# Two attention blocks on 4 x 256 x 32 x 32: first loads on one queue, a symmetric gram matrix, the last sum in three parts, new engine orders

## The diff under test

**First loads.** SP loads batch 0 of x in two DMAs of 512 KB, then wk and wq (in another layout of the rows, the same for both and for bq), wo, wv, wd and the rest, with no wait between them. ACT's queue keeps only gn_w, gn_b and bq: gn_w and gn_b come as four rows of 128 words, and a new PE step `VT` turns them. `bn.0` stands ahead of `hb` on DVE, and `HX` behind `VAR.0` on PE.

**First chain split.** A is made in two halves, `AH` and `A`. `qb` and `bb` move from DVE to ACT, `x0n.0.1` from DVE to POOL. The bias product `BG` goes to `sum_ps` and is scaled by DVE's `gb`, on which `hG.0.0` and `W` wait.

**Gram matrix.** `ATT` leaves out the block of high by high parts below the diagonal: the 8 matmuls of the second half of the channels have 384 columns instead of 512. `AT` takes the missing block from the turned one and now waits for `sA`. `sA` is two DVE instructions and `aA` three, where each was one.

**Last sum.** `O2.3.1` is made in three parts one behind the other: half of the channels, then two parts of 256 pixels of the other half, the last in a score slot (`TL`). DVE reads that by `foTL`, and SP stores it.

**Orders.** All five tables are written anew. `MEAN.1` goes from behind `SV` to behind `V.0.1`, and `FD.0.0` from behind `O0.0.1` to behind `S2.0.3`.

```diff
-    HX MEAN.0 BG VAR.0 WO TG A B G.0.0 W S0.0.0 SV MEAN.1 S0.0.1 S0.0.2 S0.0.3 G.0.1 V.0.1 VAR.1 S0.0.4 S0.0.5 V.0.0
-    S0.0.6 S0.0.7 O0.0.0x2 MX.0 O0.0.0x3 G.1.0 O0.0.0x3 S0.1.0 S0.1.1 S0.1.2 S0.1.3 O0.0.1x8 FD.0.0 V.1.0 G.1.1
-    FBC.0 V.1.1 ATT.0 O0.1.0x1 S2.0.0 O0.1.0x1 AT.0 O0.1.0x1 S2.0.1 O0.1.0x1 S2.0.2 O0.1.0x1 FD.0.1 S2.0.3 O0.1.0x3
-    ET.0 S0.1.4 S0.1.5 S0.1.6 S0.1.7 O2.0.0x1 S2.0.4 O2.0.0x4 S2.0.5 O2.0.0x2 G.2.0 O2.0.0x1 S2.0.6 O2.0.0x2 S0.2.0
...
-    O2.2.1x3 ET.3 O2.2.1x2 FD.3.1 S2.3.6 O2.3.0x1 S2.3.7 O2.3.0x9 O2.3.1x10
...
+    VT MEAN.0 BG VAR.0 HX AH WO TG A B G.0.0 W S0.0.0 SV S0.0.1 S0.0.2 S0.0.3 G.0.1 V.0.1 MEAN.1 V.0.0 VAR.1 S0.0.4
+    S0.0.5 S0.0.6 S0.0.7 O0.0.0x5 MX.0 G.1.0 O0.0.0x3 S0.1.0 S0.1.1 S0.1.2 S0.1.3 O0.0.1x8 V.1.0 G.1.1 FBC.0 V.1.1
+    ATT.0 O0.1.0x1 S2.0.0 O0.1.0x1 S2.0.1 AT.0 O0.1.0x2 S2.0.2 O0.1.0x1 S2.0.3 FD.0.0 O0.1.0x1 S0.1.4 ET.0 S0.1.5
+    O0.1.0x2 S0.1.6 S0.1.7 O2.0.0x2 FD.0.1 O2.0.0x2 S2.0.4 O2.0.0x1 G.2.0 S2.0.5 O2.0.0x5 S2.0.6 S0.2.0 S2.0.7
...
+    S2.3.1 O2.2.0x3 AT.3 O2.2.0x1 FD.3.0 S2.3.2 S2.3.3 O2.2.1x3 S2.3.4 S2.3.5 O2.2.1x5 ET.3 O2.2.1x2 FD.3.1 S2.3.6
...
-    hb bn.0.0 bn.0.1 hs spread.0 qb bb gb gvar.0 hw st1.0 gs x0n.0.0 x0n.0.1 x0n.1.0 x0l.0.0 lA x0l.0.1 bn.1 x0n.1.1
...
+    bn.0.0 bn.0.1 hb spread.0 gvar.0 hs st1.0 x0n.0.0 gs x0n.1.0 x0l.0.0 x0l.0.1 lA bn.1 gb hw aB x0n.1.1 lG.0.0
+    bn.2 cb max0.0.0 lS r0.0.0 max0.0.1 max0.0.2 b0.0.0 r0.0.1 lB max0.0.3 b0.0.1 bn.3 lG.0.1 r0.0.2 lV.0.1 spread.1
...
+    rstd.0 x0n.0.1 x0l.1.0 x0l.1.1 rstd.1 xnl.1.0 xnl.1.1 x1l.0.0 x1l.0.1 xnl.2.0 xnl.2.1 x1l.1.0 x1l.1.1 st.0.1.1
...
+    st.1.0.0 st.2.0.1 st.0.0.0 st.3.1.0 st.3.1.1 st.2.0.0 st.2.1.1
...
             for m in range(CH):
-                for h in range(CHUNKS):
-                    sp.dma_start(xs[0][:, m, cols(h, QC)], x_dram[0, :, m, cols(h, QC)]).then_inc(x0_loaded[m][h], 16)
-            load_v(BQ, bq, bq_loaded)
-
-            sp.wait_ge(x0_loaded[1][1], 16)
+                sp.dma_start(xs[0][:, m, :], x_dram[0, :, m, :]).then_inc(x0_loaded[m], 16)
+            load_pairs(wk_sb, wk, wk_loaded)
+            load_pairs(wq_sb, wq, wq_loaded)
+            load_w(wo_sb, wo, wo_loaded)
+            load_w(wv_sb, wv, wv_loaded)
             load_w(wd_sb, wd, block1_loaded)
             sp.dma_start(wb_sb, wb).then_inc(block1_loaded, 16)
...
+            part = slice(c * QC + QC // 2, (c + 1) * QC)
+            sp.wait_ge(score_done[s], used + 1)
+            sp.dma_start(out_dram[b, :, 1, part], xs[b][:, 1, part]).then_inc(tail_stored, 16)
             sp.wait_ge(out_stored, 16 * CHUNKS * CH * BATCH)
+            sp.wait_ge(tail_stored, 16)
...
+                elif name == "x0n":
+                    c, m = n
+                    pool.wait_ge(affine_made, 1)
+                    pool.tensor_scalar(xn[:, m, cols(c, QC)], xs[0][:, m, cols(c, QC)], stat[:, GAIN, 0, m:m + 1],
+                                       stat[:, SHIFT, 0, m:m + 1], ALU.mult, ALU.add).then_inc(xn0_made[c][m], 1)
...
-            for n, v in ((GN_W, gn_w), (GN_B, gn_b)):
-                with nc.allow_non_contiguous_dma(reason="vectors of 256 words"):
-                    act.dma_start(vecs[:, n, :], v.rearrange("(m p) -> p m", p=P)).then_inc(gn_loaded, 16)
-            load_w(wk_sb, wk, wk_loaded)
-            load_w(wq_sb, wq, wq_loaded)
+            for n, v in enumerate((gn_w, gn_b)):
+                act.dma_start(gn_rows[n * CH:(n + 1) * CH, :], v.rearrange("(m p) -> m p", p=P)).then_inc(gn_loaded, 16)
+
+            act.dma_start(vecs[:, BQ, :], bq.rearrange("(p m) -> p m", m=CH)).then_inc(bq_loaded, 16)
...
+                elif name == "qb":
+
+                    act.wait_ge(consts_made, 7)
+                    act.wait_ge(wq_abs, 1)
+                    for m in range(CH):
+                        last = act.activation(h_wide[:, m, :], ones[:, :], ACT.Copy, scale=vecs[:, WQ_SUM, m:m + 1])
+                    last.then_inc(r_bound_made, 1)
...
-                dve.wait_ge(gn_loaded, 32)
-                magnitude(x_bound[:, 0, 0, :], vecs[:, GN_W, :])
-                link(magnitude(x_bound[:, 1, 0, :], vecs[:, GN_B, :]))
+                s, ps = wait_full("VT")
+                dve.tensor_copy(vecs[:, GN_W:GN_W + 2, :], ps[:, 0:2 * CH].rearrange("p (v m) -> p v m", m=CH))\
+                    .then_inc(score_done[s], 1)
+                dve.wait_ge(score_done[s], SCORE["VT"][1] + 1)
+                link(magnitude(x_bound[:, 0:2, 0, :], vecs[:, GN_W:GN_W + 2, :]))
                 link(dve.scalar_tensor_tensor(vecs[:, H_BOUND, :], x_bound[:, 0, 0, :], DEVIATION, x_bound[:, 1, 0, :],
...
+                    dve.wait_ge(k_bias_full, 1)
+                    dve.tensor_scalar(vecs[:, G_BIAS, :], sum_ps[1][:, 0:CH], of0(T_INVERSE), 2.0 ** 13, ALU.mult, ALU.mult)\
+                        .then_inc(g_bias_made, 1)
...
-                        last = pe.matmul(ps[:, cols(m, QC)].rearrange("p (a k q) -> p a k q", a=2, k=CH), xt[:, c, m, 0, u, :],
-                                         xt[:, c, :, :, u, :].rearrange("p k a q -> p a k q"),
+
+                        parts = xt[:, c, :, :, u, :].rearrange("p k a q -> p (k a) q")
+                        last = pe.matmul(ps[:, m * QC + m * P:(m + 1) * QC], xt[:, c, m, 0, u, :], parts[:, m:, :],
...
+                if use == LAST_SUM:
+
+                    for u in range(CHUNKS):
+                        done(f"FD.{b}.{u}")
+                    s, _, _ = SCORE["TL"]
+                    for m, dst, part, steps, full in ((0, sum_ps[0], slice(0, QC), 2, sum0_full),
+                                                      (1, sum_ps[1][:, 0:width], slice(0, width), 4, sum1_full),
+                                                      (1, score_ps[s][:, 0:width], slice(width, QC), 4, score_full[s])):
+                        for t in range(NT):
+                            last = product(dst[:, :], both(v, every, t, cols(m)),
+                                           [land[:, k % HALVES, piece, t, part] for piece in range(2)],
+                                           False, t == NT - 1)
+                            if t == NT - 1:
+                                last.then_inc(full, 1)
+                            if t % steps == steps - 1:
+                                yield
+                    return
...
-                    s, _, before = SCORE[f"ATT.{n[0]}"]
-                    pe.wait_ge(score_staged[s], before + 1)
-                    square_turn(step, cross_sb)
+                    done(f"ATT.{n[0]}")
+                    symmetric_turn(step)
```

More of the change, by code:

```diff
@@ L327, in _ @@
             sp.wait_ge(wot_turned, 1)
+            sp.wait_ge(k_bias_full, 1)
             load_x(3)
@@ L468, in _ @@
                     last.then_inc(wq_abs, 1)
+                elif name == "qb":
[4 more added lines that the diff above has]
+                    last.then_inc(r_bound_made, 1)
+                elif name == "bb":
+                    act.wait_ge(consts_made, 7)
+                    act.wait_ge(bq_loaded, 16)
+                    act.activation(vecs[:, BQ_BOUND, :], vecs[:, BQ, :], ACT.Abs, scale=1.01).then_inc(bq_bounded, 1)
+                    act.wait_ge(bq_bounded, 1)
+                    for m in range(CH):
+                        last = act.activation(bq_wide[:, m, :], ones[:, :], ACT.Copy, scale=vecs[:, BQ_BOUND, m:m + 1])
+                    last.then_inc(r_bound_made, 1)
                 elif name == "hA":
-                    s, ps = full("A")
+                    s, ps = full("AH")
                     act.wait_ge(a_scale_made, 1)
@@ L1009, in weight_product, with weight_half @@
                 for m in range(CH):
-                    for oh in range(CH):
-                        last = pe.matmul(ps[:, m * C:(m + 1) * C], lhs[:, oh, cols(m)], rhs[:, oh, :],
-                                         start=(oh == 0), stop=(oh == CH - 1))
+                    last = weight_half(ps, lhs, rhs, m)
+                return last
+            def weight_half(ps, lhs, rhs, m):
+                for oh in range(CH):
+                    last = pe.matmul(ps[:, m * C:(m + 1) * C], lhs[:, oh, cols(m)], rhs[:, oh, :],
+                                     start=(oh == 0), stop=(oh == CH - 1))
                 return last
@@ L1194, in sum_steps, with tail @@
                     yield
+            def tail(use):
+                _, (b, c) = numbers(LAST_SUM)
+                done(f"ET.{b}")
+                x1_ready(b, c)
+                _, ps = enter(use)
+                for i in range(CH):
+                    product(ps[:, 0:QC // 2], both(et_p, every, i, cols(1)), x1_of(b, c, i, slice(QC // 2, QC)), i == 0, False)
             pe.wait_ge(consts_made, 7)
```

226 lines of the change are left out of this document (120 added, 106 removed).

## What the kernel has to compute

```python
# block 0, with _L0 weights
h = group_norm(x, gn_w, gn_b)                 # 32 groups
q, k, v = conv1x1(h, wq, bq), conv1x1(h, wk, bk), conv1x1(h, wv, bv)
w = softmax(einsum('bcq,bck->bqk', q, k) / sqrt(256), axis=-1)
x = x + conv1x1(einsum('bqk,bck->bcq', w, v), wo, bo)
# block 1, with _L1 weights; fa is x as (4, 256, 1024)
att = einsum('bcn,bdn->bcd', fa, fa)          # gram matrix, symmetric
feat_e = einsum('bcd,bdn->bcn', softmax(max(att) - att), fa)
att_s = softmax(einsum('bkn,bkm->bnm', conv1x1(x, wb, bb), conv1x1(x, wc, bc)), axis=-1)
feat_p = einsum('bcm,bnm->bcn', conv1x1(x, wd, bd), att_s)
out = (beta * feat_e + x) + (alpha * feat_p + x)
```

## Where the time went without the edit

| | us |
|---|---|
| median of 3 runs | 409.31 |
| lowest, highest | 408.29, 409.42 |
| the profiled execution, own time | 408.6 |
| its span, first to last instruction | 406.1 |
| PE busy | 385.8 (95%) |
| DVE busy | 295.0 (73%) |
| ACT busy | 262.4 (65%) |
| POOL busy | 43.5 (11%) |

### Profiler output for the unedited kernel

One profiled execution on the slowest core, in us unless ns is written; L12 is line 12 of the kernel. 1 busy time (PEld: TensorE's weight loads), 2 busy tenths in 40 slices (PEclk: granted clock), 3 DMA queues, 4 the chain that ended last, 5 costly groups with the idle time before them and its releaser, 6 DMA issues.

```text
span 406.1 us, 5604 instructions
## 1 busy us (share of the span) xinstructions
PE 385.8 (95%) x2002; PEld 199.9 (49%) x2002; DVE 295.0 (73%) x501; ACT 262.4 (65%) x392; POOL 43.5 (11%) x44
## 2 busy tenths in 40 slices
PE   0978998999999999999999999999999999999995
PEld 0844553446555444444574444454445554545442
DVE  3897899664799788666789855676777986897521
ACT  2334857575977967868776695556875868886600
POOL 1020104022000240020000150002000020000051
PEclk9999999999999999999999999999999999999999
DMA  5740442616805544952444575672644677454783
GB/s 167 221 162 2 103 104 53 156 39 128 146 0 125 136 103 102 210 105 52 105 104 105 104 125 130 134 106 64 145 103 104 105 159 126 103 132 105 155 258 129
DMA packets 156074, 47.88 MB, mean 118 GB/s; under 512 B 152400, under 2 KB 153744, under 8 KB 156048
## 3 DMA queue, kind: packets, MB, share of 16 engines
q1 hardware_dynamic: 153136, 42.29, 48.4%
q0 software_dynamic: 1280, 4.20, 2.9%
q10 hardware_dynamic: 1632, 1.05, 0.9%
HBM read 5.58 MB, written 4.19 MB: 24 GB/s over the span
## 4 chain that ended last, share of the span: by engine, by line
PE 89%; DVE 7%; DMA 1%; ACT 1%; issue 1%; POOLq 0%; POOL 0%; ACTq 0%; DVEq 0%
PE sum_ps L998 15%; PE sum_ps L999 15%; PE sum_ps L1000 15%; PE score_ps L998 11%; PE score_ps L1000 11%; PE score_ps L999 11%; PE score_ps L1125 3%; PE score_ps L1151 3%; DVE bn_raw L838 2%; PE score_ps L1139 1%; DMA vecs<-in_L_conv_gn_b_dram 1%; DVE pieces L587 1%; DVE negmax L808 1%; PE score_ps L1160 1%; ACT exps L441 1%
## 5 line engine op out<-in xcount | busy, mean ns | idle before, releaser
L587 DVE SCALAR_TENSOR_TENSOR pieces<-exps,recip,pieces 128x1024 f16<-128x1024 f32 x64 | 86.1, 1352 | 28.2 <-ACT pieces L453 28.0
L453 ACT ACTIVATE pieces<-exps,recip 128x1024 f16<-128x1024 f32 x64 | 72.4, 1140 | 23.1 <-DVE recip L816 15.2
L808 DVE TENSOR_REDUCE negmax<-score_ps 128x1 f32<-128x1024 f32 x64 | 77.8, 1216 | 7.2 <-PE score_ps L1000 4.2
L441 ACT ACTIVATE exps<-score_ps,negmax_s,block 128x1024 f32<-128x1024 f32 x32 | 38.3, 1198 | 34.6 <-DVE negmax_s L809 26.8
L998 PE MATMUL score_ps<-xn_h,g_h 128*128 128x512 f16 x128 | 49.0, 383 | 3.6 <-DVE g_l L584 2.0
L441 ACT ACTIVATE exps<-score_ps,negmax_s,scales 128x1024 f32<-128x1024 f32 x32 | 38.3, 1198 | 20.0 <-DVE negmax_s L809 16.2
L1000 PE MATMUL score_ps<-xn_h,g_l 128*128 128x512 f16 x128 | 49.1, 384 | 0.0
L999 PE MATMUL score_ps<-xn_l,g_h 128*128 128x512 f16 x128 | 49.0, 383 | 0.0
L998 PE MATMUL sum_ps<-land,fd_h 128*128 128x512 f16 x128 | 48.5, 379 | 0.0
L998 PE MATMUL sum_ps<-land,v_h 128*128 128x512 f16 x128 | 48.5, 379 | 0.0
L1000 PE MATMUL sum_ps<-land,fd_l 128*128 128x512 f16 x128 | 48.5, 379 | 0.0
(11 more groups left out here) (218 smaller groups left out, 665.3 us busy)
## 6 DMA issues: line engine op xcount, KB each, us to landing
out_dram<-x POOLq DMA_DIRECT2D x16, 256.0 KB, 3.4
x<-in_x_dram SPq DMA_DIRECT2D x6, 512.0 KB, 5.2
x<-in_x_dram SPq DMA_DIRECT2D x4, 256.0 KB, 4.8
land<-pieces SPq DMA_TRANSPOSE x64, 3.7
x<-in_L_conv_wk_dram ACTq DMA_DIRECT2D x1, 256.0 KB, 6.5
x<-in_L_conv_wq_dram ACTq DMA_DIRECT2D x1, 256.0 KB, 6.7
x<-in_L_conv_wo_dram ACTq DMA_DIRECT2D x1, 256.0 KB, 3.2
land<-in_L_conv_wd_dram SPq DMA_DIRECT2D x1, 256.0 KB, 3.7
```

The lines of the kernel that those rows point to most:

```text
L441: act.activation(exps[:, n % 2, :], score_ps[s][:, :], ACT.Exp, bias=negmax_s[:, at], scale=unit_of(use), accum_out=rowsum[:, at]).then_in ...
L453: act.activation(pieces[:, n % 2, 0, :], exps[:, n % 2, :], ACT.Copy, scale=recip[:, n % RING:n % RING + 1]).then_inc(high_piece, 1)
L587: return dve.scalar_tensor_tensor(dst, src, scale, high_part, ALU.mult, ALU.subtract)
L808: link(dve.tensor_reduce(negmax[:, at], ps[:, :], AX.X, ALU.max, negate=True))
```

## Forecast, written ahead of the run

PE was taken to bound the bulk, with 20.3 us of waits at the ends. Terms -3.0 -0.9 -3.0 +1.3 -1.7 +1.0 -0.6 sum to -6.9: span 399.2, time 402.4 us, range 398.9 to 405.8.

## Measured

The edit saved 1.5% of the run time.

The changed kernel takes 403.28 us, the median of four runs (402.37 to 404.85), where the kernel before took 409.37 beside it: a ratio of 0.985, with a 95% interval of 0.981 to 0.989. Forecast were 402.4, with 398.9 to 405.8. The profiled execution took 403.54, of which 401.6 are its span (first to last instruction); before it was 408.6 and 406.1.

The account below looks back on a forecast made before the run.

Parts of the forecast that it names:

- `G.0.0` (20.88 to 17.90): Head, up to the first f16 product: x arrives earlier, so it starts at 17.9, -3.0 us (bounds -1.5 to -3.9).
- `S0.0.0` (27.40 to 23.46): Head, from G.0.0 on: less DVE work ahead of lG.0.0, so S0.0.0 starts at 23.5, -0.9 us (0 to -1.5).
- `S0.0.1` (34.50 to 26.99): Head, behind S0.0.0: it takes G.0.0's free slot and skips the exponential's wait, -3.0 us; -1.0 with the low clock.
- waits up to `G.1.0`: PE behind S0.0.1: new waits of 0.5, 0.6, 1.1 and 0.2, one old wait gone, net +1.3 us (-1.1 to +2.8).
- The head up to S0.0.1: Start of the kernel: the first three terms, -3.0 to G.0.0, -0.9 to S0.0.0 and -3.0 to S0.0.1.
- the wait before `G.1.0`: Start of the next projections: PE was to wait 0.2 us, where it meets POOL's xnl.
- rival 1: New head: PE's low clock falls there, costing 1.3 us on S0.0.0 and 0.5 on SV, time 404.2; chance 0.17.
- signs of a wrong prediction: Profile after: first bn_raw at 6 or later, clock under 1.00 behind 20 us, or over 2 us idle between 100 and 370.
- The first turn to block 1: PE around FBC.0: lost cover makes FBC.0 wait 0.5 and S2.0.0 wait 0.4 us, +1.0 (0 to +2).
- The gram term: ATT on PE: 8 of 16 matmuls lose a quarter of their columns, 0.43 us four times, -1.7 (lower bound 0).
- The tail: Behind the last matmul: shorter last addition and SP's store move the last landing from 3.45 to 2.85, -0.6 us (0 to -1.2).

## Afterwards

### Why the prediction was right, and where it was not

Each term by its anchors in the two traces:

| term | forecast | measured |
|---|---|---|
| `G.0.0` (20.88 to 17.90) | -3.0 | -3.0 |
| `S0.0.0` (27.40 to 23.46) | -0.9 | -1.0 |
| `S0.0.1` (34.50 to 26.99) | -3.0 | -3.6 |
| waits up to `G.1.0` (69.03 to 64.73) | +1.3 | +3.2 |
| low clock behind `G.1.0` | 0 | +1.7 |
| `FBC.0` to `S2.0.0`, without the gram matrix | +1.0 | +1.0 |
| gram matrix | -1.7 | -1.7 |
| behind the last matmul | -0.6 | -1.3 |
| rest | 0 | +0.2 |
| span | -6.9 | -4.5 |

The own time fell by 5.1, since what lies outside the span went from 2.5 to 1.9. The medians fell by 6.1: the profiled execution of before was 0.7 under its median, that of after 0.3 over it. So the median came within 0.9 of the forecast partly by luck: the span missed by 2.4, and 0.6 outside it and 1.0 from where the two profiled executions lie, neither of them forecast, brought 1.6 back. Part of that 1.0 is the clock. Of 49 runs of the kernel before that were taken beside the experiments (a fiftieth, of 1054 us, is left out), 21 had a mean clock of 0.991 or less, with spans of 406.4 to 409.0; none of the four runs of the changed kernel had. At 0.993 to 0.997 the spans are 405.2 to 407.3 before and 401.2 to 402.8 after, at 0.998 or more 404.1 to 405.6 and 400.5 (one run): at like clock the change is worth some 4.2 of span.

**The head up to S0.0.1** held in its sizes. Of its causes the runs show the single words (1.2 at `MEAN.0`, beside a spread of the landing that is as large, see the end) and the slot (by the run with `MEAN.1` moved back). `bn.0` ahead of `hb` was not tested by itself; by the estimate above it is 0.8 of the 3.0. The rest, about 1.0, would be x ahead of wk and wq, which no run shows. `S0.0.1` gained 0.6 more than forecast: `S0.0.0` and `SV` took 3.5 and not 3.8, and I had charged `MEAN.1`'s 0.3 to this term, which came later. The term itself counted on the low clock of the earlier trace rows leaving that place, with -1.0 as its bound if it came back. In the profiled execution it left; the paragraph on the low clock has the traces in which it did not.

**The step that failed is the wait before `G.1.0`**, put at 0.2 "where PE meets POOL's xnl". It was 2.06. The other three waits of that step were 0.56, 0.37 and 1.00 for the forecast 0.5, 0.6 and 1.1. PE didn't meet POOL, DVE did: I never asked what POOL's subtractions do to the instructions of DVE beside them. In the new order POOL ran both one behind the other, with `bnd.0` right behind their start, and two of the four `x_diag` stood still. The trace of before had the sign: its longest `x_diag` was 2152 ns and its median 284, so one of the four had stood 1.9 behind POOL there:

```profile
L764 DVE TENSOR_SCALAR x_diag<-ident,x_max x4: 281/284/2152, 62.0 to 62.6; 128x128 fp32r<-128x128 f32 x4
62.48 2.18 POOL L383 TENSOR_TENSOR xn_l<-xn,xn_h 128x1024 f16<-128x1024 f32 x1 [12.61 <-ACT xn_h L431]
```

The start that I gave for `G.1.0`, 62.8, was besides 0.6 ahead of what my terms sum to, 63.4.

**The low clock** was rival 1, at a chance of 0.17 and a price of 1.8, on `S0.0.0` and `SV`. In the profiled execution of the changed kernel it came elsewhere, behind the new wait. But the place and the price that I had named were right for other traces: from `S0.0.0` to `S0.0.1` the order is the same in the changed kernel and in nine of the ten others, and it took 3.53 to 3.55 in five of these traces and 5.16 to 5.22, with the low clock in it, in the other five (both with `b0.0.4` moved, the full gram matrix, both tails in one piece). That is 1.7 for it. Three of those five still have the wait of 2.1 before `G.1.0` and no low clock behind it, and the runs with the words and with two queues have that wait and no low clock at all. So that the new wait brought the low clock is not shown. Every low stretch of these traces began behind a wait of PE of 1.0 to 2.4, but most such waits had none, and what settles it stays open. My list of signs of a wrong prediction had a clock under 1.00 behind 20 us, and that sign came. On the new head the low clock stood in five traces of ten, where I had given it 0.17.

The Trainium skill, TensorE: Matmul & The Clock Gate, part 1, says that where the change falls differs between runs of one kernel. The runs of the kernel with `bnd.0` first agree in that three have a mean clock of 1.00 and three of 0.995 or 0.996; where it fell in each of them no trace shows, since only one of the six is kept.

**The first turn to block 1** had the right size, 1.0, by the wrong wait, which is luck: `FBC.0` and `S2.0.0` waited for nothing, `ATT.0` waited 0.84 for its second transpose, issued at 98.62 and landed 5.3 later. `FBC.0` was spared since `x1l.0.1` took 2.13 on POOL and not the 2.73 of the earlier trace rows, which stood beside DVE's `pieces<-exps,recip,pieces`, two inputs from SBUF, from 98.61 to 99.89. **The gram term** was exact. **The tail** was sized at half. SP issues 0.55 behind the end of the last matmul, where I had 0.6, and its store lands 2.0 later, 2.6 behind that end where I had 2.85. Before, the last store of POOL landed 3.4 to 3.7 behind it, near my 3.45. So the last landing moved by 1.0 and the span's end by 1.2 to 1.3. The run with one piece and the old order of the stores gives 5.4 again for 3.7.

### What to carry to other kernels

Before a step on VectorE is counted with its usual duration in a new order, look for GpSimd work beside it: a spread of one shape from 0.28 to 2.15 us in the old trace is the sign, and a small instruction in front of a long queue is the worst one to be held. If a step is on PE's path, try it ahead of what releases GpSimd: here that gained 2.5 us up to `G.1.0`. Compare medians only after the mean clock of the runs has been looked at, since one low stretch (1.7 us) is as large as most terms here. Where buffers are used in turn, moving one step moves the partner of all steps behind it, so read which step frees the slot before counting on the cover.

### What the runs showed that I had not expected

Two instructions of 8 columns, 0.15 and 0.17 us elsewhere, took 1.65 and 1.99 beside GpSimd. A second queue for wk and wq took nothing from x: `MEAN.0` at 6.87 against 6.97. And x's second 512 KB landed at different times in programs whose first instructions are the same: `MEAN.0` started at 6.65 to 7.12 in eight of the traces with the new loads, but at 8.39 and 8.88 in the two kernels whose last sum is in one piece, though the code of their first loads is that of the changed kernel. wk, third on the same queue, landed 5.1 to 5.6 behind its issue in five traces with the changed kernel's loads and 6.6 and 6.7 in two. The cause is open. The spread of x is as large as the effect of the single words (8.15), for which the dip to 106 GB/s and not the time alone is the evidence.
